# Attention on one core: the causal mask moves from TensorE's matmuls to GpSimd (a select on the exponentials) and VectorE (inside the maximum)

## The chip, the core and the metric

The kernel runs on one core of a Trainium2 chip. A core has TensorE (PE; its weight loads are shown as PEld), VectorE (DVE), ScalarE (ACT), GpSimd (POOL) and SyncE (SP, which issues DMAs here). They run side by side and wait for each other through semaphores. The metric is the device time of one execution in microseconds; less is better.

## The reference

The program is a stack of four pre-normalised layers over x of shape (4, 1024, 256): a Mamba layer, a top-2 mixture of experts, an attention layer, and an expert-choice mixture. The change touches the attention layer alone:

```python
q = _rope((x @ Wqa @ Wqb).reshape(b, s, 16, 16))
kv = (x @ Wkva @ Wkvb).reshape(b, s, 4, 16, 2)      # 4 key-value heads, each serves 4 query heads
...
scores = jnp.einsum('bqhd,bkhd->bhqk', q, k) * scale
causal = jnp.triu(jnp.ones((s, s), dtype=bool), k=1)
scores = jnp.where(causal[None, None], -jnp.inf, scores)
w = jax.nn.softmax(scores, axis=-1)
out = jnp.einsum('bhqk,bkhd->bqhd', w, v).reshape(b, s, E)
return out @ Wout + bout
```

A key that comes after the query (above the diagonal) must get weight zero.

## The kernel before, in words

The attention stage goes through 16 units, one for each batch entry (4) and key-value head (4). A unit has 4 query heads (`j`, 0 to 3) and 8 key blocks of 128 keys (`kb`, 0 to 7; `KB = 8`, `P = 128`). Four things happen in a unit, spread over the engines in an order written out by hand:

- **Maxima, two units ahead.** PE computes scores with the queries as rows (`maxima_scores`, L1633), in 36 pieces for a head group; a piece fills one of two PSUM banks. VectorE takes the row maximum (`take_max`, L1781) and frees the bank. Where a part of the piece lies on the diagonal, PE adds the mask with one more matmul of 128 columns, identity times mask (L1636). There are 48 parts in a unit, 32 of them with a diagonal. `MAX_SHARE = (7, 7, 6, 5, 4, 4, 1, 2)` says how many pieces go with which key block. VectorE then combines the two halves of a row (`whole`, L1787), PE turns the maxima (L1643), VectorE cuts them into three bfloat16 parts, and they go through DRAM into three more rows of Q, so that the next scores come out with the maximum subtracted.
- **Scores, transposed.** PE computes scores with the keys as rows (`scores_t`, L1686) for one key block and one head, and adds the mask with a matmul of 128 columns (L1688), 32 in a unit. ScalarE takes the exponential into `attn_pt` (L1760). Two score buffers alternate between even and odd heads, so scores 2 of a block wait for exponential 0, and scores 0 of the next block for exponential 2.
- **Weighing V.** `weigh_v` (L1705, in two halves) multiplies the exponentials of a block with V, after the next block's scores 0 and 1. `attn_pt` has two buffers, for even and odd key blocks. ScalarE copies the finished unit out (`copy_out`, L1749), within the next unit's block 0.
- **Projection.** In the units that follow the end of a batch entry ("out"), PE also transposes the outputs and multiplies them with Wout; VectorE adds the result to X.

Per key block PE's order is: scores 0, scores 1, first half of L1705 for the block before, second half, scores 2, scores 3, with the maxima pieces (and turns, and projection) in between.

The kinds of units are "first" (1), "mid" (10), "out" (3), "late" (1) and "last" (1); late and last have no maxima to make. In front of them stands a fill that makes the maxima of the first two units, with PE and VectorE alone. `units(...)` unrolls the first and the last ones and loops over the batch entries between them (`fori`).

GpSimd has little to do in this stage: it copies V of the first batch entry (L1610), adds the bias `bout` to all of X in one instruction (L1612), and copies V of the next batch entry when a unit has been weighed (L1616). VectorE starts with a memset of three rows of K (L1770), a cast of the identity to bfloat16 (L1771) and a cast of the mask (L1773); PE waits for all three (`consts`).

Of the kernel before, what the change touches and what calls it, by code (L numbers as in the profile page):

```python
# [1236 lines left out]
BIG = -1e30  # L1237

# [264 lines left out]
def attention_weights(n, g):  # L1503
    mask_f = n.sb("mask_f", [P, 2, P])
    w_out = n.sb("w_out", [P, KC, DM])
    bout = n.sb("bout", [P, DM])
    loads = Loads(n, "attn", [(mask_f[:, :, :], g["c_mask"].rearrange("p (a b) -> p a b", a=2)),
                              (w_out[:, :, :], g["wout"].rearrange("(k p) c -> p k c", p=P)),
                              (bout[:, :], g["bout"][None, :].to_broadcast([P, DM]))])
    return mask_f, w_out, bout, loads  # L1510


def attention(nc, g, v_all, q_dram, k_dram, m_dram, weights):
    with ExitStack() as ctx:
# [25 lines left out]
        o_step = n.sem("o_step")  # L1540
        block = ctx.enter_context(nc.Block())
# [5 lines left out]
        def units(fori, fill_unit, unit, ending):  # L1547
# [7 lines left out]
            with fori(0, BATCH - 1) as b:  # L1555
# [4 lines left out]
                unit(b + 1, 0, "out", b * per_batch + k, k % 2)  # L1560
            at += (BATCH - 1) * per_batch
# [46 lines left out]
        def _(pool):  # L1608
            for kv in range(NKV):
                pool.tensor_copy(V[:, kv, :, :], v_all[:, 0:KB, kv, :]).then_inc(v_made, 1)  # L1610
            loads.wait(pool)
            pool.tensor_tensor(X[:, :, :], X[:, :, :], bout[:, None, :].to_broadcast([P, NT, DM]), ALU.add).then_inc(x_biased, 1)  # L1612
            with pool.Fori(0, BATCH - 1) as b:
                for kv in range(NKV):
                    pool.wait_ge(pv_done, KB * (b * NKV + kv + 1))
                    pool.tensor_copy(V[:, kv, :, :], v_all[:, bass.ds((b + 1) * KB, KB), kv, :]).then_inc(v_made, 1)  # L1616

        @block.tensor
        def _(pe):
            loads.wait(pe)  # L1620
            pe.wait_ge(consts, 3)

            def maxima_scores(mb, mkv, e, k, bank):
# [6 lines left out]
                for tile, part, at, width in bankful(i):  # L1630
                    k0 = part * BANK
                    diagonal = (tile + 1) * P - k0 <= BANK
                    mm = pe.matmul(PS[:, bank, at:at + width], Q[0:KR, mkv, j, tile * P:(tile + 1) * P],  # L1633
                                   K[0:KR, mkv, k0:k0 + width], start=True, stop=not diagonal, skip_group_check=True)
# [40 lines left out]
            def scores_t(b, kv, kb, j, skip):  # L1675
# [8 lines left out]
                for i, at in enumerate(range(0, width, BANK)):  # L1684
                    wd = min(BANK, width - at)
                    mm = pe.matmul(PS[:, b0 + i, 0:wd], K[:, kv, kb * P:(kb + 1) * P], Q[:, kv, j, kb * P + at:kb * P + at + wd],  # L1686
                                   start=True, stop=i > 0, skip_group_check=True)
                mm2 = pe.matmul(PS[:, b0, 0:P], ident_b[:, :], mask[:, 1, :], start=False, stop=True, skip_group_check=True)  # L1688
# [757 lines left out]
```

## Time and profile before

| what | us |
|---|---|
| median of 3 runs (3064.15 to 3067.4) | 3065.36 |
| the profiled execution's own time | 3070.39 |
| its span, first to last instruction | 3068.4 |
| attention: fill, maxima of two units | 62.2 |
| a mid unit / an out unit / the late unit | 34.0 / 48.9 / 28.1 |
| PE busy over the span | 2399.6 |
| DVE busy over the span | 1995.2 |
| GpSimd busy over the span | 1265.6 |

The span is what the hardware profiler saw of one execution; the time of that execution is 2 us longer, and it lies 5 us above the median of the unprofiled runs. Busy times of engines overlap. PE's busy time contains the latency of matmuls that follow each other in a pipeline, so that it overstates how full PE is.

### The profile page before, as it was taken

How to read it: one execution, taken by the hardware profiler on the slowest of the kernel's cores; microseconds unless marked ns; L12 is line 12 of the kernel's file. 1: busy time of each engine (PE TensorE's matmuls, PEld its weight loads, DVE VectorE, ACT ScalarE, POOL GpSimd, SP SyncE). 2: the span in 40 equal slices, each digit the busy share in tenths (PEclk: the TensorE clock that was granted, in tenths of full speed). 3: DMA queues.
4: the chain of work that ended last, by engine and by line, in shares of the span. 5: the costliest groups of instructions: out<-in, count | busy, mean ns of one | idle time of the engine just before them, and what ended most of it. 6: DMA issues, size and time to landing. Idle time of an engine off the chain costs nothing. (4 is left out here: it accounts for less than half of the span.)

```text
span 3068.4 us, 36222 instructions
## 1 busy us (share of the span) xinstructions
PE 2399.6 (78%) x10411; PEld 1261.6 (41%) x10413; DVE 1995.2 (65%) x2898; ACT 1028.3 (34%) x1511; POOL 1265.6 (41%) x696
## 2 busy tenths in 40 slices
PE   6676377777777877389994669999999733999998
PEld 3222132333333333256773313444444321666666
DVE  6888899999999998643333787868686265121110
ACT  3554333333333332212222605646465420211111
POOL 0334688888888887046651320000000001233332
PEclk9877688988988999689996859999999855999999
DMA  3333612313214110644433331202020032232322
GB/s 109 132 119 111 223 52 96 124 42 115 90 41 147 59 41 14 215 105 65 65 60 77 103 39 29 42 18 40 18 39 2 4 110 77 59 72 62 82 60 30
DMA packets 141562, 228.91 MB, mean 75 GB/s; under 512 B 25536, under 2 KB 89600, under 8 KB 141120
## 3 DMA queue, kind: packets, MB, share of 16 engines
q1 hardware_dynamic: 115312, 191.23, 20.0%
q0 software_dynamic: 26112, 35.96, 7.3%
q8 instruction: 72, 1.18, 0.2%
q14 instruction: 66, 0.54, 0.1%
HBM read 149.81 MB, written 77.34 MB: 74 GB/s over the span
## 5 line engine op out<-in xcount | busy, mean ns | idle before, releaser
L788 POOL TENSOR_TENSOR scan_hC<-scan_h,scan_c_all 128x1024 f32<-128x1024 f32 x256 | 612.2, 2404 | 108.3 <-DVE scan_h L717 106.5
L634 PE MATMUL banks<-scan_hC,all_ident 128*128 128x512 f32 x1024 | 534.1, 656 | 1.7 <-POOL scan_hC L788 1.7
L717 DVE TENSOR_TENSOR_SCAN scan_h<-scan_dA,banks 128x1024 f32<-128x1024 f32 x192 | 438.9, 2286 | 17.6 <-ACT scan_dA L687 1.6
L1760 ACT ACTIVATE attn_pt<-banks 128x256 f32<-128x256 f32 (+7 forms) x512 | 314.3, 651 | 333.8 <-PE banks L1688 329.6
L687 ACT ACTIVATE scan_dA<-scan_dt,mamba_a_neg 128x1024 f32<-128x1024 f32 x192 | 220.7, 1150 | 416.1 <-DVE scan_h L717 412.6
L1781 DVE TENSOR_REDUCE attn_m_lo<-banks 128x1 f32<-128x512 f32 (+3 forms) x512 | 288.1, 587 | 79.3 <-PE banks L1636 53.6
L624 PE MATMUL banks<-mamba_bc_parts,scan_pick 96*128 (+1 forms) x384 | 137.0, 444 | 242.6 <-DVE scan_h L717 206.9
L634 PEld LDWEIGHTS banks<-scan_hC,all_ident 128*128 128x128 f32 x1024 | 217.2, 212 | 206.6 <-issue 180.0
L1633 PE MATMUL banks<-attn_K,attn_Q 96*128 96x512 bf16 (+3 forms) x768 | 248.2, 357 | 44.9 <-DVE attn_mask L1773 27.4
L2250 DVE TENSOR_TENSOR ffn_y<-banks,ffn_gates 128x512 f32<-128x512 f32 x32 | 22.1, 692 | 358.6 <-PE banks L2149 351.8
L705 DVE TENSOR_TENSOR banks<-scan_du,banks 128x1024 f32<-128x1024 f32 x192 | 232.0, 1208 | 3.2 <-DMA scan_du<-scratch_du 3.2
L1686 PE MATMUL banks<-attn_Q,attn_K 99*128 99x512 bf16 (+3 forms) x768 | 209.3, 335 | 25.6 <-ACT attn_pt L1760 12.0
L2149 PE MATMUL banks<-ffn_w,ffn_hT 128*128 128x256 f32 x1024 | 228.6, 380 | 0.0
L2133 PE MATMUL banks<-ffn_xgT,ffn_w 128*128 128x512 f32 x512 | 228.5, 599 | 0.0
L2086 POOL DMA_INDIRECT out<-ffn_y,ffn_ids x64 | 101.0, 1578 | 296.7 <-DVE ffn_y L2250 287.0
L1616 POOL COPY attn_V<-attn_v_all 128x256 f32 x12 | 4.8, 402 | 505.2 <-PE banks L1705 505.2
L2149 PEld LDWEIGHTS banks<-ffn_w,ffn_hT 128*128 128x128 f32 x1024 | 191.9, 190 | 28.5 <-issue 4.3
L624 PEld LDWEIGHTS banks<-mamba_bc_parts,scan_pick 96*128 96x128 bf16 x384 | 31.6, 106 | 401.3 <-DVE scan_h L717 306.3
L2075 POOL DMA_INDIRECT ffn_xg<-scratch_xn_rows,ffn_ids x64 | 62.8, 981 | 307.1 <-DVE ffn_ids L2235 284.3
L1705 PE MATMUL banks<-attn_pt,attn_V 128*32 128x512 f32 (+3 forms) x1536 | 162.9, 499 | 1.7 <-issue 0.7
L775 POOL TENSOR_TENSOR scan_dBu<-scan_du,scan_b_all 128x1024 f32<-128x1024 f32 x64 | 150.9, 2358 | 11.6 <-DMA scan_b_all<-scratch_bc 11.6
L1633 PEld LDWEIGHTS banks<-attn_K,attn_Q 96*128 96x128 bf16 x768 | 76.6, 101 | 190.4 <-DVE attn_m_lo L1781 65.4
(267 smaller groups left out, 3814.8 us busy)
## 6 DMA issues: line engine op xcount, KB each, us to landing
scan_c_all<-scratch_bc SPq DMA_DIRECT2D x64, 512.0 KB, 4.8
ffn_w<-in_e_w SPq DMA_DIRECT2D x16, 1024.0 KB
attn_Q<-scratch_q SPq DMA_DIRECT2D x96, 128.0 KB
scratch_z<-front_zs SPq DMA_DIRECT2D x8, 1024.0 KB
scratch_x<-front_xc SPq DMA_DIRECT2D x8, 1024.0 KB
scratch_dt<-front_dt SPq DMA_DIRECT2D x8, 1024.0 KB
scratch_du<-front_du SPq DMA_DIRECT2D x8, 1024.0 KB
scan_dt<-scratch_dt SPq DMA_DIRECT2D x16, 512.0 KB, 6.2
```

What stands on the lines that cost most here:

```text
L624: mm = pe.matmul(PS[:, (s % 2) * HALVES + i, :], pick[:, s, :], bc_parts[:, bass.ds(b * SEQ + i * BANK, BANK)], start=True, stop=True)
L634: mm = pe.matmul(PS[:, YB + i, :], ident[:, :], hC[:, s % NHC, i * BANK:(i + 1) * BANK], start=s == 0, stop=s == NST - 1, skip_group_check ...
L687: act.activation(to, dt[:, m % 2, :], ACT.Exp, scale=a_neg[:, m, s:s + 1]).then_inc(dA_done, 1)
L705: dve.tensor_tensor(pair_of(s), du[:, m % 2, :], pair_of(s), ALU.mult).then_inc(dve_bu, 1)
L717: dve.tensor_tensor_scan(h[:, s % 2, :], decay, drive, 0.0, ALU.mult, ALU.add).then_inc(scanned, 1)
L788: pool.tensor_tensor(hC[:, s % NHC, :], h[:, s % 2, :], c_all[:, s, :], ALU.mult).then_inc(hC_done, 1)
L1633: mm = pe.matmul(PS[:, bank, at:at + width], Q[0:KR, mkv, j, tile * P:(tile + 1) * P], K[0:KR, mkv, k0:k0 + width], start=True, stop=not d ...
L1686: mm = pe.matmul(PS[:, b0 + i, 0:wd], K[:, kv, kb * P:(kb + 1) * P], Q[:, kv, j, kb * P + at:kb * P + at + wd], start=True, stop=i > 0, sk ...
L1760: act.activation(pt[:, kb % 2, j, 0:width], PS[:, SB_ + (j % 2) * 2:SB_ + (j % 2) * 2 + 2, :].rearrange("p a n -> p (a n)")[:, 0:width], A ...
L1781: op = dve.tensor_reduce(dst, PS[:, bank, at:at + width], AX, ALU.max)
L2133: mm = pe.matmul(PS[:, HB + (hp % 2) * 2 + i, :], w1[:, s, k, (2 * hp + i) * P:(2 * hp + i + 1) * P], xgT[:, pr, k, :], start=k == 0, stop ...
L2149: mm = pe.matmul(PS[:, YB + z, hf * DM:(hf + 1) * DM], hT[:, pr, c, j * P:(j + 1) * P], w2[:, s, c, :], start=c == 0, stop=c == HC - 1, sk ...
```

## The change

PE no longer adds masks. For the maxima, VectorE adds a mask and takes the maximum in one pass over the piece (`tensor_tensor_reduce`, the parts with a diagonal; the mask of [128, 512] is zero but for its last 128 columns); it writes the masked scores back into the bank and the maximum beside. For the transposed scores, ScalarE takes the exponential of everything, and GpSimd then sets the elements above the diagonal to zero: `affine_select` on 128 x 4 x 128 elements of `attn_pt`, one for each key block, in place, after the block's four exponentials (`pt_made`). L1705 now waits for this select (`future_cut`) instead of the exponentials. The casts of identity and mask go. On GpSimd the bias add now stands behind the selects of the first unit, and the order of GpSimd and of VectorE is written out over all batch entries instead of looping.

The parts of the diff stand in the order GpSimd, PE (`maxima_scores`, `scores_t`, `weigh_v`), VectorE (the start, `take_max`, the loop).

```diff
+def cut_future(w):
+    for kb in range(KB):
+        pool.wait_ge(pt_made, w * GH * KB + (kb + 1) * GH)
+        own = pt[:, kb % 2, :, 0:P]
+        pool.affine_select(own, own, pattern=[[0, GH], [1, P]], compare_op=ALU.is_ge, fill=0.0, base=0,
+                           channel_multiplier=-1).then_inc(future_cut, 1)
+cut_future(0)
 pool.tensor_tensor(X[:, :, :], X[:, :, :], bout[:, None, :].to_broadcast([P, NT, DM]), ALU.add).then_inc(x_biased, 1)
-with pool.Fori(0, BATCH - 1) as b:
+for b in range(BATCH):
     for kv in range(NKV):
-        pool.wait_ge(pv_done, KB * (b * NKV + kv + 1))
-        pool.tensor_copy(V[:, kv, :, :], v_all[:, bass.ds((b + 1) * KB, KB), kv, :]).then_inc(v_made, 1)
+        w = b * NKV + kv
+        if w:
+            cut_future(w)
+        if b < BATCH - 1:
+            pool.wait_ge(pv_done, KB * (w + 1))
+            pool.tensor_copy(V[:, kv, :, :], v_all[:, (b + 1) * KB:(b + 2) * KB, kv, :]).then_inc(v_made, 1)
...
-                    if diagonal:
-                        mm = pe.matmul(PS[:, bank, at + width - P:at + width], ident_b[:, :], mask[:, 0, :],
-                                       start=False, stop=True, skip_group_check=True)
...
-                mm2 = pe.matmul(PS[:, b0, 0:P], ident_b[:, :], mask[:, 1, :], start=False, stop=True, skip_group_check=True)
-                mm2.then_inc(st_made, 1)
+                mm.then_inc(st_made, 1)
...
-                    pe.wait_ge(pt_made, w * GH * KB + (kb + 1) * GH)
+                    pe.wait_ge(future_cut, w * KB + kb + 1)
...
-            dve.tensor_copy(ident_b[:, :], ident[:, :]).then_inc(consts, 1)
             loads.wait(dve)
-            dve.tensor_copy(mask[:, :, :], mask_f[:, :, :]).then_inc(consts, 1)
-            dve.wait_ge(consts, 3)
...
-                    op = dve.tensor_reduce(dst, PS[:, bank, at:at + width], AX, ALU.max)
+                    src = PS[:, bank, at:at + width]
+                    if (tile + 1) * P - part * BANK <= BANK:
+                        op = dve.tensor_tensor_reduce(src, src, mask[:, BANK - width:BANK], 1.0, LOWEST, ALU.add, ALU.max, dst)
+                    else:
+                        op = dve.tensor_reduce(dst, src, AX, ALU.max)
...
-            units(dve.Fori, fill_unit, unit, ending)
+            units(None, fill_unit, unit, ending)
```

GpSimd's rows from the start of the stage, before (AFFINE_SELECT does not occur there; the L1616 rows stand in a loop):

```order
L1610 COPY attn_V<-attn_v_all 128x256 x4
L1612 TENSOR_TENSOR all_X<-all_X,attn_bout 128x8192
L1613 UNCONDITIONAL_BRANCH
L1613 ISA
L1616 ISA
L1616 COPY attn_V<-attn_v_all 128x256
```

And of the change, at the same place (L1618, L1630 and L1638 are the copies and the bias add, L1626 the select; the ISA row is a reload of GpSimd's function library):

```order
L1618 COPY attn_V<-attn_v_all 128x256 x4
L1626 ISA
L1626 AFFINE_SELECT attn_pt<-attn_pt 128x4x128 x8
L1630 TENSOR_TENSOR all_X<-all_X,attn_bout 128x8192
L1638 COPY attn_V<-attn_v_all 128x256
L1626 AFFINE_SELECT attn_pt<-attn_pt 128x4x128 x8
L1638 COPY attn_V<-attn_v_all 128x256
```

The bias add now stands between the eight selects of the first unit and those of the second.

VectorE's rows from the start of the stage into the fill, before:

```order
L1770 MEMSET attn_K 3x4096
L1771 CAST attn_ident_b<-all_ident 128x128
L1773 CAST attn_mask<-attn_mask_f 128x256
L1781 TENSOR_REDUCE attn_m_lo<-banks 128x1 x6
L1781 TENSOR_REDUCE attn_m_hi<-banks 128x1
```

And of the change (L1797 is the fused pass, shown by its PSUM output's size; L1799 the plain reduce):

```order
L1787 MEMSET attn_K 3x4096
L1797 ISA banks,attn_m_lo<-banks,attn_mask 128x128
L1797 ISA attn_m_lo 128x1
L1797 ISA banks,attn_m_lo<-banks,attn_mask 128x384
L1797 ISA attn_m_lo 128x1
L1797 ISA banks,attn_m_lo<-banks,attn_mask 128x512
L1797 ISA attn_m_lo 128x1
L1799 TENSOR_REDUCE attn_m_lo<-banks 128x1 x2
```

The two casts are gone, and each fused pass is followed by an instruction of its own that writes the 128x1 result.

## Rows read from the trace of the kernel before

**Rows 1.** Busy time per stretch: us, each engine, PE's granted clock, DMA, GB/s.

```profile
1765.00:1775.00 10.00, 0.00 (x0) 0.00 (x0) 9.09 (x2) 1.25 (x1) 10.00 (x5) 0.50 0.91 128
1784.00:1846.20 62.20, 47.60 (x162) 14.32 (x163) 50.64 (x103) 0.00 (x0) 0.00 (x0) 0.50 0.08 11
2104.20:2138.20 34.00, 33.07 (x267) 14.62 (x266) 26.97 (x58) 20.33 (x34) 0.40 (x1) 1.00 0.15 31
2034.20:2070.10 35.90, 35.10 (x267) 15.22 (x266) 26.89 (x56) 20.48 (x33) 0.40 (x1) 0.94 0.09 20
```

**Rows 2.** Timeline, PE: a mask matmul and the next; start, us.

```profile
2132.23 0.22 PE L1688 MATMUL banks<-attn_mask,attn_ident_b 128*128 128x128 bf16 x1
2132.29 0.27 PE L1633 MATMUL banks<-attn_K,attn_Q 96*128 96x256 bf16 x1
```

**Rows 3.** Timeline, a mid unit, blocks 2 and 6: last exponential, first L1705.

```profile
2120.47 0.80 ACT L1760 ACTIVATE attn_pt<-banks 128x768 f32<-128x768 f32 x1
2122.05 0.16 PEld L1705 LDWEIGHTS banks<-attn_pt,attn_V 128*32 128x32 f32 x8 [0.27 <-issue]
2135.31 0.38 ACT L1760 ACTIVATE attn_pt<-banks 128x256 f32<-128x256 f32 x1
2136.18 0.16 PEld L1705 LDWEIGHTS banks<-attn_pt,attn_V 128*32 128x32 f32 x8 [0.26 <-issue]
```

**Rows 4.** Timeline, the late unit, blocks 1 and 6: the same.

```profile
2378.75 0.91 ACT L1760 ACTIVATE attn_pt<-banks 128x896 f32<-128x896 f32 x1
2380.20 0.16 PEld L1705 LDWEIGHTS banks<-attn_pt,attn_V 128*32 128x32 f32 x8 [0.16 <-issue]
2396.10 0.38 ACT L1760 ACTIVATE attn_pt<-banks 128x256 f32<-128x256 f32 x1
2396.75 0.16 PEld L1705 LDWEIGHTS banks<-attn_pt,attn_V 128*32 128x32 f32 x8
```

**Rows 5.** Timeline, the start of the stage.

```profile
1766.38 17.42 POOL L1612 TENSOR_TENSOR all_X<-all_X,attn_bout 128x8192 f32<-128x8192 f32 x1
1769.38 14.50 DVE L1771 CAST attn_ident_b<-all_ident 128x128 bf16<-128x128 f32 x1
1783.80 0.28 DVE L1773 CAST attn_mask<-attn_mask_f 128x256 bf16<-128x256 f32 x1
1784.18 0.27 PE L1633 MATMUL banks<-attn_K,attn_Q 96*128 96x128 bf16 x1 [27.45 <-DVE attn_mask L1773]
```

**Rows 6.** Timeline, end of unit 0: last exponentials, then unit 1's first L1705.

```profile
1882.42 0.45 ACT L1760 ACTIVATE attn_pt<-banks 128x128 f32<-128x128 f32 x2 [0.73 <-PE banks L1688]
1889.15 0.15 PEld L1705 LDWEIGHTS banks<-attn_pt,attn_V 128*32 128x32 f32 x5 [0.32 <-issue]
```

**Rows 7.** Groups on GpSimd (count, busy, mean ns), and ACT handing to GpSimd.

```profile
L1616 POOL COPY attn_V<-attn_v_all 128x256 f32 x12 | 4.8, 402 | 505.2 <-PE banks L1705 505.2
L474 POOL TENSOR_TENSOR front_lw<-front_lw,front_relu 128x512 f32<-128x512 f32 x32 | 53.8, 1710 | 214.7 <-ACT front_lw L394 214.7
...
1745.35 0.23 ACT L1357 ACTIVATE attn_v_all<-banks 128x64 f32 x1
1745.74 1.58 POOL L1420 TENSOR_TENSOR proj_turned<-proj_qk,attn_sin 128x640 f32<-128x640 f32 x1 [5.12 <-ACT attn_v_all L1357]
```

**Rows 8.** Timeline, an out unit, block 4: last exponential, first L1705.

```profile
2168.28 0.60 ACT L1760 ACTIVATE attn_pt<-banks 128x512 f32<-128x512 f32 x1
2171.96 0.14 PEld L1705 LDWEIGHTS banks<-attn_pt,attn_V 128*32 128x32 f32 x6 [0.23 <-issue]
```

**Rows 9.** Groups on VectorE, and two reads in a row from the timeline.

```profile
L1781 DVE TENSOR_REDUCE attn_m_lo<-banks 128x1 f32<-128x512 f32 x20 | 13.4, 687 | 1.8 <-PE banks L1633 1.4 <-PE banks L1636 0.4
L2250 DVE TENSOR_TENSOR ffn_y<-banks,ffn_gates 128x512 f32<-128x512 f32 x32 | 22.1, 692 | 358.6 <-PE banks L2149 351.8 <-issue 6.7
L1787 DVE TENSOR_TENSOR attn_m_lo<-attn_m_lo,attn_m_hi 128x16 f32<-128x16 f32 x16 | 2.8, 175 | 0.5
...
2125.85 0.76 DVE L1781 TENSOR_REDUCE attn_m_hi<-banks 128x1 f32<-128x128 f32 x2
```

More of the change, by code:

```diff
@@ L1237 @@
 BIG = -1e30
+LOWEST = -3e38
 def project_weights(n, g):
@@ L1503, in attention_weights @@
 def attention_weights(n, g):
-    mask_f = n.sb("mask_f", [P, 2, P])
+    mask = n.sb("mask", [P, BANK])
     w_out = n.sb("w_out", [P, KC, DM])
     bout = n.sb("bout", [P, DM])
-    loads = Loads(n, "attn", [(mask_f[:, :, :], g["c_mask"].rearrange("p (a b) -> p a b", a=2)),
+    loads = Loads(n, "attn", [(mask[:, :], g["c_mask"]),
                               (w_out[:, :, :], g["wout"].rearrange("(k p) c -> p k c", p=P)),
                               (bout[:, :], g["bout"][None, :].to_broadcast([P, DM]))])
-    return mask_f, w_out, bout, loads
+    return mask, w_out, bout, loads
 def attention(nc, g, v_all, q_dram, k_dram, m_dram, weights):
@@ L1516, in attention @@
         PS, X, ident = g["PS"], g["X"], g["ident"]
-        mask_f, w_out, bout, loads = weights
-        mask = n.sb("mask", [P, 2, P], BF16)
-        ident_b = n.sb("ident_b", [P, P], BF16)
+        mask, w_out, bout, loads = weights
         Q = n.sb("Q", [KM, NKV, GH, SEQ], BF16)
@@ L1554, in units, with rest_of @@
             at += pieces_of("first")
-            with fori(0, BATCH - 1) as b:
+            def rest_of(b):
                 k = at
@@ L1560, in units @@
                 unit(b + 1, 0, "out", b * per_batch + k, k % 2)
+            if fori is None:
+                for b in range(BATCH - 1):
+                    rest_of(b)
+            else:
+                with fori(0, BATCH - 1) as b:
+                    rest_of(b)
             at += (BATCH - 1) * per_batch
@@ L1631, in maxima_scores @@
                     k0 = part * BANK
-                    diagonal = (tile + 1) * P - k0 <= BANK
                     mm = pe.matmul(PS[:, bank, at:at + width], Q[0:KR, mkv, j, tile * P:(tile + 1) * P],
-                                   K[0:KR, mkv, k0:k0 + width], start=True, stop=not diagonal, skip_group_check=True)
-                    if diagonal:
-                        mm = pe.matmul(PS[:, bank, at + width - P:at + width], ident_b[:, :], mask[:, 0, :],
-                                       start=False, stop=True, skip_group_check=True)
+                                   K[0:KR, mkv, k0:k0 + width], start=True, stop=True, skip_group_check=True)
                 mm.then_inc(piece_made, 1)
@@ L1686, in scores_t @@
                     mm = pe.matmul(PS[:, b0 + i, 0:wd], K[:, kv, kb * P:(kb + 1) * P], Q[:, kv, j, kb * P + at:kb * P + at + wd],
-                                   start=True, stop=i > 0, skip_group_check=True)
-                mm2 = pe.matmul(PS[:, b0, 0:P], ident_b[:, :], mask[:, 1, :], start=False, stop=True, skip_group_check=True)
-                mm2.then_inc(st_made, 1)
+                                   start=True, stop=True, skip_group_check=True)
+                mm.then_inc(st_made, 1)
             def weigh_v(b, kv, kb, half):
@@ L1780, in take_max @@
                     dst = m_hi[:, mkv % 2, j, tile - 4:tile - 3] if part else m_lo[:, mkv % 2, j, tile:tile + 1]
-                    op = dve.tensor_reduce(dst, PS[:, bank, at:at + width], AX, ALU.max)
+                    src = PS[:, bank, at:at + width]
+                    if (tile + 1) * P - part * BANK <= BANK:
+                        op = dve.tensor_tensor_reduce(src, src, mask[:, BANK - width:BANK], 1.0, LOWEST, ALU.add, ALU.max, dst)
+                    else:
+                        op = dve.tensor_reduce(dst, src, AX, ALU.max)
                 op.then_inc(piece_read, 1)
```

5 lines of the change are left out of this document (3 added, 2 removed).

## The prediction

> **What bounds the kernel now.** The change touches one stage, attention, which the program enters at about 1765 us and leaves at 2438 us of the 3068 us span. I read the stretches first: a fill of 62.2 us in which only maxima are made, with TensorE's clock granted at 0.50 and VectorE busy 50.64 us, and then units (one key-value head of one batch entry each). A plain unit lasts 34.0 us at clock 1.00, with PE busy 33.07, DVE 26.97, ACT 20.33 and GpSimd 0.40 [rows 1]. There are 16: 11 of this kind (10 "mid" and the "first"), 3 "out" units of about 49 us that carry the output projection, and a "late" and a "last" one of 28 us without maxima.
>
> PE's busy time overstates it. In the order of time a mask matmul is shown with 0.22 us, but the next matmul starts 0.06 us after it [rows 2]: matmuls are pipelined, so one that goes is worth 0.06 us of PE at the full clock, and about 0.11 at half.
>
> What paces a unit is a ring. Each of its 8 key blocks goes: PE makes scores 2 and 3, ACT takes their exponentials, PE makes the next block's scores 0 and 1, then multiplies the exponentials with V (L1705). From the end of a block's last exponential to the start of its L1705 there is 0.78 us at block 2 and 0.49 at block 6 of a plain unit; blocks 3 to 5, read in the same way, give 0.65, 0.86 and 0.33, blocks 0, 1 and 7 give 0.99, 1.34 and 2.06 [rows 3]. The late unit has 0.54 at block 1 falling to 0.27 at block 6 (0.54, 0.49, 0.43, 0.38, 0.32, 0.27) [rows 4]. This gap is the only room for whatever is put between exponential and L1705.
>
> The start of the stage is held by something else. GpSimd adds a bias to all of X from 1766.38 for 17.42 us, to 1783.80; a cast on VectorE (L1771) that starts at 1769.38 takes 14.50 us and ends at 1783.88; PE's first matmul follows at 1784.18 [rows 5].
>
> **The change part by part.**
> *Casts gone, start earlier: -9 us.* Nothing of VectorE then waits for that add. The first scores need Q and K of one head: 6 x (128 + 32) KB = 983 KB, and the DMA engines move 128 GB/s from 1765 to 1775 [rows 1], so they are in at about 1773 to 1775 (estimate from that row). PE starts at 1775 instead of 1784.
>
> *The bias add moves: +14 us, and +2.* GpSimd now zeroes unit 0's exponentials first, then adds, then copies V, then zeroes unit 1's. Behind the add waits the first zeroing of unit 1, behind that PE's L1705, and behind that everything. Unit 0's last exponential ends at 1882.87, unit 1's first L1705 starts at 1889.15 [rows 6], 6.3 us later. After: 0.16 (handing over) + 0.75 (select) + 17.42 + 0.40 (V copy) + 0.75 + 0.10 = 19.6 us, so 13.3 us are lost. If VectorE's small combine (L1787) falls behind the start of the add and is held as the cast was, DVE's last work of unit 1's start is held too, and nearly the whole add shows, 18 us. I take 14. PE then restarts cold: after the loop's turn, where PE also idles, the clock averages 0.94 and a unit takes 35.90 instead of 34.00 us [rows 1], hence +2.
> The row shows the cast held by the add. The Trainium skill, "SBUF — State Buffer", section "Who interferes with whom", says that VectorE in a two-port mode, or with two inputs in SBUF, is fully blocked by a GpSimd instruction that got there first. By it L1787 would be held as well and the term would be 18 instead of 14 if L1787 came second.
>
> *GpSimd's select: the price that is unknown.* AFFINE_SELECT over 128 x 512 does not occur. From below: a copy of 256 elements takes 0.40 us; from above: a two-input add of 512 elements takes 1.71 [rows 7]. It has one input and one output, so it is nearest to the copy; two of them would be 0.80, one launch less is somewhat under that: I take 0.75. ACT to GpSimd costs 0.16 (1745.58 to 1745.74) [rows 7], and handing on to PE 0.10, as from the cast's end at 1784.08 [rows 5]. So L1705 starts no earlier than 1.0 us after the last exponential. In a plain unit blocks 2 to 6 then lose 0.22 + 0.35 + 0.14 + 0.67 + 0.51 = 1.9 us. In the late unit 6.0 - 2.4 = 3.6; in the last one 0.95 more, since its block 7 has almost no gap. Behind a late L1705 on PE stand the next maxima and scores 2 and 3, so VectorE and ACT get their work later by as much.
> The rows bracket the select between 0.40 and 1.71. The Trainium skill, "GPSIMD Engine Reference", section "Performance pitfalls for Q7 kernels", gives a compare-and-select body 2.03 cycles per element, unless it is unrolled twice. At its 1.2 GHz that is 0.87 us plus a launch, say 1.05 (an estimate from that page); the sum would then be +55 instead of +28. No run here shows a select.
>
> *Mask matmuls gone: -1.0 us per plain unit.* 64 of them at 0.055 are 3.5 us of PE, but only those between one L1705 and the next block's exponentials shorten the ring: one per block in scores 2, and some 10 of the 32 in the maxima there. In the out units PE is the pace at blocks 2 to 6 (3.1 us of gap at block 4 [rows 8]), so the select hides there, and some 38 masks count: -2 us each, -6. Late and last: -0.45 each.
>
> *The masked maximum: +0.7 us per plain unit.* The fused pass over 512 columns should take what reduce (0.69) and a two-input pass from PSUM (0.69) take [rows 9]. But the order shows a second instruction behind each, which writes the 128x1 result: 512 more on VectorE. From below: two reads of 128 and 384 take 0.76 where one of 512 takes 0.69, so 0.07 each; from above: a small operation by itself, 0.18 [rows 9]. I take 0.10: 3.2 us per unit. VectorE has 7 us idle there; it sets the pace only in blocks 0 and 1, where 13 of the 32 stand, half of it on the ring. In the fill it is 6.4 us against 11.6 idle, and PE gives back 0.11 per mask: between -3 and +6, I take +2.
>
> *At nothing:* the reload row (L1626 ISA) before the first select, since GpSimd waits there through the fill; unrolling on DVE and GpSimd, which wait at the loop's turn for PE anyhow.
>
> *Sum:* -9 + 14 + 2 + 2 + 11 x 1.6 (1.9 - 1.0 + 0.7) - 6 + 7 (3.1 and 4.0) = +28 us. On the profiled execution's 3070.4 that is 3098; its time lies 5 us above the median, so on 3065.4 it is **3093 us**.
>
> **The rivals.**
> 1. *The select is slow.* At the 2.13 ns per element of the bias add (17.42 us over 8192) with a launch, it takes 1.2 us, and L1705 waits 1.46. Plain units then lose 4.8 - 0.3 = 4.5, late and last 15 together, out units gain only 0.8: +70, 3135. At the upper bound of 1.71 it is about +125. For it: a compare and an index per element. Against it: one input.
> 2. *The select is so cheap that it is covered.* At 0.40 L1705 waits 0.66; plain units lose 0.5 and gain it back: +3 in all, no change. Against it: twice the copy's elements.
> 3. *Faster.* PE is the real pace, so each of the masks returns its 0.055. PE busy 33.07 of 34.0 speaks for it; ACT and PE waiting for each other in nearly every block speaks against it. Plain units 1.9 - 3.5 + 0.7 = -0.9 (-10 in all), out units -3.5 (-10), late and last +5, fill -3, start and bias add +6: -13, 3052. It decides when more than about 50 of a unit's 64 masks lie on the ring.
>
> **How the numbers follow.** Forecast 0.53, rival 1 0.20, rival 2 0.12, rival 3 0.15. A measurement of this kernel tells 0.2%, 6 us, from no change. So faster 0.15, same 0.12, slower 0.73. The range of 3056 to 3150 takes in the forecast, rival 2, rival 1 to a select of about 1.4 us and the weaker half of rival 3; the forecast's own range is 3072 to 3120.
>
> **What would show it.** PE's first attention matmul at about 1775; a hole of 13 to 18 us on PE, ACT and DVE around 1890, under GpSimd's add; L1705 released by GpSimd at blocks 2 to 6, with a select near 0.75 us; late units of 31 us instead of 28; plain units near 35.6. The prediction is wrong if the select is off by some tenths (each 0.1 us is worth about 7 us over the stage), if the result's own instruction on VectorE takes much more than 0.1, or if the hole isn't there.

## The result, and the profile after

The changed kernel took 3081.43 us (median of 5 runs, 3076.83 to 3084.11), the kernel before 3066.58 in the same comparison: a ratio of 1.0049, with a 95% interval of 1.0035 to 1.0063. It is slower by 15 us; 3093 was forecast.

The profiled execution of the changed kernel is its fastest one (3076.83), that of before lies 3.8 us above its median, so that the two traces differ by 6.5 us of span (3074.9 and 3068.4) and not by 15. What the traces can say is where the time inside the attention stage moved. From VectorE's memset to the end of the last exponential the stage took 660.3 us before and 671.2 after. The table splits these 10.8 us; a unit is counted from its first exponential to the next unit's first.

| stretch | before | after | difference |
|---|---|---|---|
| memset to PE's first matmul | 18.31 | 9.36 | -8.95 |
| first matmul to first exponential (fill) | 63.16 | 61.84 | -1.32 |
| units 0 and 1 | 70.21 | 89.56 | +19.35 |
| the nine other plain units | 310.56 | 311.56 | +1.00 |
| three out units | 142.54 | 138.74 | -3.80 |
| late and last unit | 55.55 | 60.09 | +4.54 |

The windows of the changed kernel answer to [rows 1]: the fill, unit 1, unit 2 (a plain one), the late and the last unit.

```profile
1772.43:1834.27 61.84, 44.04 (x101) 8.71 (x102) 52.81 (x166) 0.00 (x0) 0.00 (x0) 0.50 0.26 34
1870.66:1923.83 53.17, 33.87 (x203) 11.62 (x202) 45.20 (x89) 20.31 (x34) 22.46 (x10) 0.80 0.13 20
1923.83:1957.99 34.16, 30.73 (x203) 10.62 (x202) 27.84 (x89) 20.17 (x34) 5.49 (x10) 1.00 0.19 32
2374.13:2403.89 29.76, 22.09 (x154) 6.55 (x153) 2.59 (x9) 19.87 (x34) 5.10 (x9) 1.00 0.01 2
2403.89:2434.23 30.34, 23.96 (x150) 6.36 (x148) 1.36 (x4) 19.97 (x33) 4.55 (x8) 0.89 0.00 1
```

The plain unit has lost 64 matmuls and 2.3 us of PE's busy time, VectorE has 0.9 us more, GpSimd 5.1 more, and the unit is as long as before (34.16 for 34.02). Unit 1 is the odd one: 53.17 us, with 45.20 us of VectorE and 22.46 of GpSimd, and the clock at 0.80.

The start, in order of time, which answers to [rows 5]: PE's first matmul now ends its wait with a load of K, 9.4 us after the memset, and not with a cast.

```profile
1763.08 3.47 DVE L1787 MEMSET attn_K<- 3x4096 bf16 x1 [5.99 <-PEq L1257]
1772.43 1.01 PE L1654 MATMUL banks<-attn_K,attn_Q 96*128 96x128 bf16 x3 [18.49 <-DMA attn_K<-scratch_k]
```

The passage from unit 0 to unit 1, in order of time: GpSimd, then VectorE, then PE.

```profile
1869.68 0.64 POOL L1626 TENSOR_SCALAR_AFFINE_SELECT attn_pt<-attn_pt 128x512 f32<-128x512 f32 x1 [2.17 <-ACT attn_pt L1777]
1870.29 17.43 POOL L1630 TENSOR_TENSOR all_X<-all_X,attn_bout 128x8192 f32<-128x8192 f32 x1
...
1870.50 17.25 DVE L1805 TENSOR_TENSOR attn_m_lo<-attn_m_lo,attn_m_hi 128x16 f32<-128x16 f32 x1
1887.67 0.29 DVE L1797 CUSTOM_DVE_ANT_0 banks<-banks,attn_mask 128x128 f32<-128x128 f32 x1
1887.88 0.14 DVE L1797 DVE_READ_ACCUMULATOR2_ANT attn_m_lo<- 128x1 f32 x1
1887.88 0.59 DVE L1797 CUSTOM_DVE_ANT_0 banks<-banks,attn_mask 128x384 f32<-128x384 f32 x1
...
1871.52 0.38 PE L1654 MATMUL banks<-attn_K,attn_Q 96*128 96x512 bf16 x1
1888.59 0.61 PE L1654 MATMUL banks<-attn_K,attn_Q 96*128 96x512 bf16 x1 [16.69 <-DVE attn_m_lo L1797]
1889.13 0.65 PE L1722 MATMUL banks<-attn_pt,attn_V 128*32 128x128 f32 x8
```

The bias add (L1630) starts 0.21 us before VectorE's combine (L1805), which takes 0.175 us elsewhere [rows 9] and 17.25 here: it ends with the add. PE fills its last free bank at 1871.5, and gets the next one 16.69 us later, from VectorE. L1722 (L1705 of before) has its zeroed exponentials at 1870.32 and stands behind that wait on PE. So it is VectorE that PE waits for here, not the select.

A place where the select does bind, block 5 of unit 2, in order of time (the last exponential; the select; then PE's weight load for L1722). The same block before is the gap of 0.33 us that the prediction gives beside [rows 3].

```profile
1951.93 0.49 ACT L1777 ACTIVATE attn_pt<-banks 128x384 f32<-128x384 f32 x1
...
1952.49 0.64 POOL L1626 TENSOR_SCALAR_AFFINE_SELECT attn_pt<-attn_pt 128x512 f32<-128x512 f32 x1 [2.76 <-ACT attn_pt L1777]
1953.18 0.16 PEld L1722 LDWEIGHTS banks<-attn_pt,attn_V 128*32 128x32 f32 x8 [0.61 <-POOL attn_pt L1626]
```

0.07 us after the exponential the select starts, it takes 0.64, and 0.05 later PE goes on: 0.76 in all. The groups give the mean of all 128 selects and of the fused passes (ns behind the busy time), which answer to [rows 7, 9].

```profile
L1626 POOL TENSOR_SCALAR_AFFINE_SELECT attn_pt<-attn_pt 128x512 f32<-128x512 f32 x128 | 81.5, 637 | 536.1 <-ACT attn_pt L1777 536.1
L1797 DVE CUSTOM_DVE_ANT_0 banks<-banks,attn_mask 128x512 f32<-128x512 f32 x128 | 90.7, 708 | 17.8 <-PE banks L1654 17.0
```

### The profile page after: what moved, and what is told of

It is laid out like the page before. It is cut to its first block and busy times, and to the rows that moved or that the text cites. A ratio compares the mean times of both kernels' runs of the same rounds, so it can differ in the third digit from the quotient of the medians.

```text
span 3074.9 us, 34286 instructions
## 1 busy us (share of the span) xinstructions
PE 2357.0 (77%) x9387; PEld 1190.2 (39%) x9389; DVE 2013.4 (65%) x3408; ACT 1025.7 (33%) x1511; POOL 1347.1 (44%) x824
## 3 DMA queue, kind: packets, MB, share of 16 engines
q8 instruction: 64, 1.05, 0.1%
## 5 line engine op out<-in xcount | busy, mean ns | idle before, releaser
L1626 POOL TENSOR_SCALAR_AFFINE_SELECT attn_pt<-attn_pt 128x512 f32<-128x512 f32 x128 | 81.5, 637 | 536.1 <-ACT attn_pt L1777 536.1
L1654 PE MATMUL banks<-attn_K,attn_Q 96*128 96x512 bf16 (+3 forms) x768 | 237.7, 361 | 74.8 <-DVE attn_m_lo L1797 23.5
L1797 DVE CUSTOM_DVE_ANT_0 banks<-banks,attn_mask 128x128 f32<-128x128 f32 (+3 forms) x512 | 242.0, 516 | 81.0 <-PE banks L1654 80.1
L1799 DVE TENSOR_REDUCE attn_m_lo<-banks 128x1 f32<-128x512 f32 x256 | 174.3, 689 | 24.1 <-PE banks L1654 22.5
L1722 PE MATMUL banks<-attn_pt,attn_V 128*32 128x512 f32 (+3 forms) x1536 | 165.1, 505 | 13.7 <-POOL attn_pt L1626 9.9
L1654 PEld LDWEIGHTS banks<-attn_K,attn_Q 96*128 96x128 bf16 x768 | 68.7, 100 | 254.8 <-DVE attn_m_hi L1797 69.4
```

The costliest lines, as they stand in the source:

```text
L1797: op = dve.tensor_tensor_reduce(src, src, mask[:, BANK - width:BANK], 1.0, LOWEST, ALU.add, ALU.max, dst)
L1799: op = dve.tensor_reduce(dst, src, AX, ALU.max)
```

## The experiments

Each was measured beside the kernel before on the same chip. "Ratio" is the time over that of before there, with its 95% interval. "Stage" is the trace's time from VectorE's memset to the end of the last exponential, one profiled execution; "plain" is a plain unit at clock 1.00 (for the doubled selects one at 0.93). The medians carry the run-to-run spread of the whole program, so that causes are read from stage and unit.

| kernel | median us | ratio | stage | plain |
|---|---|---|---|---|
| before | 3066 to 3067 | 1 | 660.3 | 34.02 |
| the change | 3081.4 | 1.0049 (1.0035 to 1.0063) | 671.2 | 34.16 |
| 1 add in front | 3057.7 | 0.9977 (0.9966 to 0.9987) | 654.0 | 34.14 |
| 2 before, casts on GpSimd | 3056.0 | 0.9965 (0.9951 to 0.9979) | 651.1 | 34.02 |
| 3 VectorE's half | 3046.2 | 0.9938 (0.9924 to 0.9951) | 639.2 | 33.32 |
| 4 GpSimd's half | 3076.3 | 1.0038 (1.0025 to 1.0051) | 667.9 | 34.83 |
| 5 no selects | 3027.9 | 0.9880 (0.9865 to 0.9896) | 627.1 | 32.46 |
| 6 double selects | 3151.2 | 1.0279 (1.0265 to 1.0293) | 740.2 | 39.62 |
| 7 selects in two parts | 3044.0 | 0.9931 (0.9918 to 0.9945) | 639.5 | 33.38 |
| 8 hybrid | 3040.3 | 0.9916 (0.9903 to 0.9930) | 635.1 | 33.17 |
| 9 hybrid, two parts | 3038.0 | 0.9908 (0.9893 to 0.9923) | 633.3 | 32.83 |
| 10 plain maximum | 3033.1 | 0.9896 (0.9881 to 0.9911) | 628.7 | 33.01 |
| 11 add after the combine | 3078.0 | 1.0038 (1.0025 to 1.0052) | 671.3 | 34.15 |
| 12 hybrid, plain maximum | 3026.1 | 0.9871 (0.9854 to 0.9887) | 621.9 | 32.48 |

The theory: the place of the bias add costs 19 us and the freed start gives back 9; what the masks did on PE and what select and fused pass do instead nearly cancel in a plain unit. The rivals: the selects themselves cost the time, or the fused passes do.

### 1. The bias add back in front

```diff
 loads.wait(pool)
+pool.tensor_tensor(X[:, :, :], X[:, :, :], bout[:, None, :].to_broadcast([P, NT, DM]), ALU.add).then_inc(x_biased, 1)
 ...
 cut_future(0)
-pool.tensor_tensor(X[:, :, :], X[:, :, :], bout[:, None, :].to_broadcast([P, NT, DM]), ALU.add).then_inc(x_biased, 1)
```

> The changed kernel with the bias add of X put back in front of the first select, everything else as in the change. Theory (the add's place costs, not the masks): unit 1's first duration falls from 53.2 to about 36.2 us less cold clock, the hole of 19 us goes, PE still starts about 9 us after the memset because no cast waits for the add any more: 3081 - 18 = about 3063, some 4 us below the kernel before. Rival A (the fused pass reads the mask from SBUF beside the bank, and is held by the add as the cast was): the hole goes, but the start is at 18 us after the memset again: about 3072. Rival B (the select and the fused pass cost the time, the hole would be filled from elsewhere): 3078 or more.

It came to 3057.7, below the kernel before. Unit 1 takes 34.14 us. The rows below, from the order of time, are GpSimd's add, VectorE's first fused passes beside it and, last, VectorE's combine at the end of unit 0.

```profile
1762.15 17.44 POOL L1620 TENSOR_TENSOR all_X<-all_X,attn_bout 128x8192 f32<-128x8192 f32 x1
...
1771.72 0.30 DVE L1797 CUSTOM_DVE_ANT_0 banks<-banks,attn_mask 128x128 f32<-128x128 f32 x1 [6.60 <-PE banks L1654]
1772.04 0.08 DVE L1797 DVE_READ_ACCUMULATOR2_ANT attn_m_lo<- 128x1 f32 x1
1772.04 0.56 DVE L1797 CUSTOM_DVE_ANT_0 banks<-banks,attn_mask 128x384 f32<-128x384 f32 x1
...
1867.87 0.18 DVE L1805 TENSOR_TENSOR attn_m_lo<-attn_m_lo,attn_m_hi 128x16 f32<-128x16 f32 x1
```

The fused passes run at their usual length in the middle of the add (1762.15 to 1779.6): with the scores in PSUM and only the mask in SBUF they are not held. Rival A falls, and so does rival B. The whole excess of the change was the add's place.

### 2. The kernel before, with its casts on GpSimd

```diff
-dve.tensor_copy(ident_b[:, :], ident[:, :]).then_inc(consts, 1)
-dve.tensor_copy(mask[:, :, :], mask_f[:, :, :]).then_inc(consts, 1)
-dve.wait_ge(consts, 3)
 ...
+pool.tensor_copy(ident_b[:, :], ident[:, :]).then_inc(consts, 1)
+pool.tensor_copy(mask[:, :, :], mask_f[:, :, :]).then_inc(consts, 1)
 pool.tensor_tensor(X[:, :, :], X[:, :, :], bout[:, None, :].to_broadcast([P, NT, DM]), ALU.add).then_inc(x_biased, 1)
```

> The kernel before, with the two casts (identity, mask) made by GpSimd ahead of its bias add instead of by VectorE; nothing of the change. Theory (the start is held by the cast that waits for the add): PE's first matmul comes 9 us after the memset instead of 18, the rest stays: 3066.6 - 9 = about 3058, so below the changed kernel by 23 us and below the changed kernel with its add in front by about 5. Rival (the loads of Q and K end the wait at about the same time as the cast, or the fill is slowed by the add beside it): 3064 or more.

3056.0. In order of time:

```profile
1764.73 3.47 DVE L1772 MEMSET attn_K<- 3x4096 bf16 x1 [5.99 <-PEq L1256]
1765.21 0.29 POOL L1612 CAST attn_ident_b<-all_ident 128x128 bf16<-128x128 f32 x1
1765.81 17.43 POOL L1614 TENSOR_TENSOR all_X<-all_X,attn_bout 128x8192 f32<-128x8192 f32 x1
1774.24 0.27 PE L1635 MATMUL banks<-attn_K,attn_Q 96*128 96x128 bf16 x1 [18.63 <-DMA attn_K<-scratch_k]
```

The cast of the identity that took 14.50 us on VectorE [rows 5] takes 0.29 on GpSimd, ahead of the add. PE starts 9.5 us after the memset. So the whole change with its add in front stands where the old masks with a free start stand: 3057.7 and 3056.0, with intervals that overlap. By the stage it is 654.0 and 651.1 us, but in that trace of experiment 1 units 5 and 6 ran at a granted clock of 0.87 and took 37.25 and 37.10 us, where the same two took 35.04 and 34.02 in experiment 2.

### 3 and 4. Each half of the change alone

Both have the casts of experiment 2. Number 3 keeps the matmul that masks the transposed scores and has no select; number 4 keeps the matmul that masks the maxima and the plain reduce. In number 3 the order of VectorE and GpSimd is written out as in the change; number 4 writes out GpSimd's and lets VectorE loop.

> VectorE's half of the change alone, on a free start: the fused pass for the maxima, the transposed scores still masked by PE, no select; the two casts on GpSimd ahead of the add. Compared with the kernel before with its casts on GpSimd. Theory (the read of the accumulator overlaps the next pass, some 0.05 us each): fill -1.3, out units about -0.5 each, plain units -0.2: 3 to 5 us below it, about 3054. Rival (512 reads of 0.14 us on VectorE each delay a bank): plain units +0.7, 8 to 10 us above it, about 3067.

> GpSimd's half of the change alone, on a free start: the select on the exponentials, no mask in the transposed scores; the maxima still masked by PE and reduced by the plain pass; the two casts on GpSimd ahead of the add. Compared with the kernel before with its casts on GpSimd. Theory (a select is on the ring in the late and last unit, +4.5, and at three blocks of a plain unit, +0.3 to +0.5 less some masks): 7 to 10 us above it, about 3067. Rival (the select is covered in all plain units and the masks return PE time): no more than 3 us above it, about 3060.

VectorE's half came to 3046.2 and GpSimd's to 3076.3; both went further than the theory, to either side. A plain unit of each, by windows (VectorE's half first, then GpSimd's, each in a fence of its own):

```profile
1871.16:1904.48 33.32, 31.83 (x235) 12.81 (x234) 28.02 (x89) 20.25 (x34) 0.40 (x1) 1.00 0.22 33
```

```profile
1872.82:1907.65 34.83, 31.99 (x234) 12.51 (x233) 26.78 (x57) 20.19 (x33) 5.47 (x10) 1.00 0.21 31
```

Against 34.02 the first is 0.70 shorter and the second 0.81 longer; the two together give the 34.14 of experiment 1 to within 0.01. The change is two edits of opposite sign in one. That the order of VectorE and GpSimd loops in 2 and is written out in 3 does not explain the gain: the plain unit between the last out unit and the late one stands outside the loop in both, at a clock of 1.00, and it too fell, from 34.43 to 33.55 us (its windows, experiment 2 first).

```profile
2325.85:2360.28 34.43, 33.12 (x266) 14.48 (x264) 27.02 (x57) 20.37 (x33) 0.00 (x0) 1.00 0.01 3
```

```profile
2314.29:2347.84 33.55, 31.80 (x234) 12.62 (x232) 28.15 (x89) 20.45 (x34) 0.00 (x0) 1.00 0.01 2
```

The medians add less neatly (-9.8 and +20.3 against +1.7); by the stage it is -11.9 and +16.8 against +2.9.

### 5 and 6. No select, and two

Number 5 is experiment 1 without selects (the lines of `cut_future` go): L1705 waits for the exponentials, and the weights above the diagonal are left in. Number 6 does each select twice.

```diff
-pe.wait_ge(future_cut, w * KB + kb + 1)
+pe.wait_ge(pt_made, w * GH * KB + (kb + 1) * GH)
```

```diff
-    pool.affine_select(own, own, ...).then_inc(future_cut, 1)
+    for twice in (half_cut, future_cut):
+        pool.affine_select(own, own, ...).then_inc(twice, 1)
+        if twice is half_cut:
+            pool.wait_ge(half_cut, w * KB + kb + 1)
```

> The changed kernel with its bias add in front, and no select at all: the second product waits for the exponentials, so that the weights above the diagonal are left in. It gives the price of the 128 selects against the changed kernel with its add in front (3057.7). Theory (the ring: each 0.76 us between last exponential and L1705 that binds is paid, in plain units too): late and last unit fall from 29.7 and 30.3 to about 27.6 and 27.0, plain units from 34.15 to about 32.8, out units by about 0.5: 11 x 1.35 + 5.4 + 1.5 = 22 less, about 3036. Rival (in plain units the select is covered, and only the units without maxima pay): 6 less, about 3052.

> The changed kernel with its bias add in front, and each select done twice, the second after the first: L1705 may start some 0.7 us later (0.64 and a hand-over) than with one, 1.46 us after the last exponential, which is also what the rival of a slow select was priced at. Theory (ring): plain units lose 0.7 at blocks 2, 3 and 5 and some 0.3 at four others, +3.3; late and last +10 together; out units +1: 36 + 10 + 3 = 49 more than 3057.7, about 3107. Rival (a late L1705 is made up for within the unit, by later blocks' slack): half of that or less in the plain units, about 3085.

Without selects 3027.9, 30 us less, beyond the theory's 22. A plain unit and the last unit:

```profile
1863.30:1895.75 32.45, 30.37 (x203) 10.65 (x202) 27.82 (x89) 20.09 (x33) 0.40 (x1) 1.00 0.22 34
2358.73:2385.43 26.70, 20.93 (x150) 6.14 (x148) 1.36 (x4) 19.87 (x33) 0.00 (x0) 1.00 0.00 1
```

A plain unit falls from 34.14 to 32.46: the selects cost there too, 1.68 us per unit. Read as in [rows 3], the eight gaps of a plain unit show how:

```
from the last exponential to L1705, us      block 0     1     2     3     4     5     6     7
before                                         0.99  1.34  0.77  0.65  0.85  0.32  0.49  2.06
no mask on PE, no select (5)                   0.98  1.25  0.66  0.59  1.03  0.27  0.45  2.00
one select (the change)                        1.14  1.25  0.76  0.76  1.15  0.76  1.15  2.00
```

The select binds at blocks 2, 3 and 5. Block 6 has grown by 0.70 as well, though its select ended 0.44 before L1705 started: there PE comes late from its earlier waits. The differences of the last two lines sum to 1.74.

With two selects the time was 3151.2, far over the theory's 3107. Two windows (a plain unit and the late one):

```profile
1873.49:1913.11 39.62, 32.53 (x202) 10.94 (x201) 28.61 (x90) 20.19 (x33) 10.59 (x18) 0.93 0.18 27
2428.41:2465.85 37.44, 26.57 (x154) 7.17 (x153) 2.83 (x9) 19.97 (x33) 10.20 (x17) 0.82 0.01 2
```

Where the select binds, L1705 starts 1.46 us after the last exponential, as expected, and a plain unit is 5.3 to 7.6 us longer, not 3.3. The granted clock, 1.00 with one select, is 0.93 here and 0.87 in most later plain units (41.17 us). The gaps of the unit above grow by 3.36 us in blocks 0 to 5, which is about the expected price, and by 1.90 in blocks 6 and 7. Block 7's gap of 2.98 us is not the select's: experiment 1, with one select, has the same 2.98 in a plain unit at a clock of 0.87, and 2.00 at 1.00. So the price of a longer select is not a straight line: the wait itself and then the slower clock.

### 7. The select in two parts

```diff
-pool.wait_ge(pt_made, w * GH * KB + (kb + 1) * GH)
-own = pt[:, kb % 2, :, 0:P]
-pool.affine_select(own, own, pattern=[[0, GH], [1, P]], ...).then_inc(future_cut, 1)
+for j0, j1 in ((0, 3), (3, 4)):
+    pool.wait_ge(pt_made, w * GH * KB + kb * GH + j1)
+    own = pt[:, kb % 2, j0:j1, 0:P]
+    op = pool.affine_select(own, own, pattern=[[0, j1 - j0], [1, P]], ...)
+op.then_inc(future_cut, 1)
```

> The changed kernel with its bias add in front, and each select in two: heads 0 to 2 after the third exponential, head 3 after the fourth. The first one runs beside the fourth exponential, and only a 128x128 select stands behind it. Theory (the path is last exponential, hand-over, select): 0.76 falls to about 0.45; late and last -0.3 at 15 blocks, -4.5; plain units -0.5 (blocks 2, 3, 5), -5.5: about 3048. Rival (a select costs mostly its launch, so that two are as long as one, or twice as many instructions get in each other's way): 3057 or more.

3044.0, 14 us below experiment 1 and 4 below the theory. By groups:

```profile
L1628 POOL TENSOR_SCALAR_AFFINE_SELECT attn_pt<-attn_pt 128x384 f32<-128x384 f32 x128 | 66.9, 523 | 465.9 <-ACT attn_pt L1779 465.9
L1628 POOL TENSOR_SCALAR_AFFINE_SELECT attn_pt<-attn_pt 128x128 f32<-128x128 f32 x128 | 37.7, 294 | 17.9 <-ACT attn_pt L1779 17.0
```

Together they are longer than one select (0.82 us for 0.64), but only 0.29 stands behind the fourth exponential, and L1705 starts 0.41 after it where that binds. Where the fourth exponential is short, the first part ends after it: at blocks 5 to 7 of the last unit the gap is 0.51, 0.61 and 0.72. A plain unit takes 33.38.

### 8 and 9. Each block with the cheaper mask

VectorE's half everywhere; the select at the blocks with room for it, the matmul at the others. Number 9 has the select in two parts, and at more blocks.

```diff
+SELECTED = {"first": (0, 1, 4, 7), "mid": (0, 1, 4, 7), "out": tuple(range(KB)), "late": (0, 7), "last": (0,)}
...
+SELECTED = {"first": (0, 1, 2, 3, 4, 7), "mid": (0, 1, 2, 3, 4, 7), "out": tuple(range(KB)), "late": (0, 1, 2, 7), "last": (0, 1, 2)}
```

> VectorE's half of the change in every unit; GpSimd's half only where the gap between last exponential and L1705 was wider than 0.76 us in the kernel before: blocks 0, 1, 4 and 7 of plain units, all of the out units, 0 and 7 of the late and 0 of the last one. Elsewhere PE masks the transposed scores. The casts are GpSimd's, ahead of the add in front. Theory (the select costs only where it binds, and a mask that goes there gives PE back its time): plain units 0.3 below VectorE's half alone (33.3), out units 1 below (46.8): 6 us below it, about 3040. Rival (with the masks gone the gaps shrink, so that the select binds there too): as VectorE's half alone or slower, 3046 to 3052.

> VectorE's half of the change in every unit, and the select in two parts (heads 0 to 2, then head 3) wherever the kernel without selects left L1705 a gap of 0.5 us or more: blocks 0 to 4 and 7 of plain units, all of the out units, 0, 1, 2 and 7 of the late and 0 to 2 of the last unit; PE masks the rest. The casts are GpSimd's, ahead of the add in front. Theory (a split select reaches L1705 about 0.41 us after the last exponential where the third one has long ended): plain units from 33.17 to about 32.7, late and last about 0.3 less: 5 us below the version with whole selects at blocks 0, 1, 4 and 7 (3040.3), about 3035. Rival (at blocks 2 and 3 the first part ends after the fourth exponential, so that the split one binds as well): 3040 or more.

Number 8 gave the 3040.3 that was expected. But a plain unit fell by 0.15 (to 33.17) and not by 0.3, and the stage by 4.1 us and not by 6, so that the number came nearer than its reasons. Number 9 has plain units of 32.83, but its first unit and its late one ran at clocks of 0.84 and 0.94, and its median of 3038.0 can't be told from number 8's; the 5 us were not shown.

### 10. The price of the fused pass

VectorE's half (3) with the plain reduce in all parts: the mask is left out of the maximum.

```diff
-src = PS[:, bank, at:at + width]
-if (tile + 1) * P - part * BANK <= BANK:
-    op = dve.tensor_tensor_reduce(src, src, mask[:, BANK - width:BANK], 1.0, LOWEST, ALU.add, ALU.max, dst)
-else:
-    op = dve.tensor_reduce(dst, src, AX, ALU.max)
+op = dve.tensor_reduce(dst, PS[:, bank, at:at + width], AX, ALU.max)
```

> VectorE's half of the change (masks of the transposed scores on PE, no select), with the plain maximum in place of the fused pass: the mask is left out of the maximum. It gives the price of fused pass and accumulator read against VectorE's half (3046.2; plain units 33.32, fill 61.7). Theory (0.04 to 0.05 us per fused pass on VectorE's queue, 1.4 to 1.6 per unit, of which the part in blocks 0 and 1 shows): plain units 0.3 less, fill 3 less: 7 us below, about 3039. Rival A (VectorE has room for it in a unit, and in the fill PE at half clock sets the pace): no more than 2 us below, 3044 to 3046. Rival B (each read delays its bank by its whole 0.14 us): plain units 1 us less, fill 9 less, some 20 us below, 3026.

3033.1, 13 us below VectorE's half. Fill and plain unit by windows:

```profile
1770.96:1829.47 58.51, 44.98 (x102) 8.84 (x103) 50.20 (x102) 0.00 (x1) 8.97 (x1) 0.50 0.28 36
1864.24:1897.25 33.01, 31.81 (x235) 12.72 (x234) 26.59 (x58) 20.25 (x33) 0.40 (x1) 1.00 0.22 33
```

The fill is 3.15 us shorter than the 61.66 of experiment 3 and a plain unit 0.31, both as the theory said; the out units (137.9 for 140.3 in all) gave 2.4 more, which it left out. VectorE's busy time in a plain unit falls by 1.43 us: a fused pass and its read together cost 0.045 more than a plain reduce.

### 11. The add behind the combine

```diff
 cut_future(0)
+pool.wait_ge(m_whole, 3)
 pool.tensor_tensor(X[:, :, :], X[:, :, :], bout[:, None, :].to_broadcast([P, NT, DM]), ALU.add).then_inc(x_biased, 1)
```

> The changed kernel as it is, with one wait more: GpSimd's bias add, still behind the selects of the first unit, starts only when VectorE has made the combine of that unit's maxima (L1805). Theory (the hole is the combine, held 17.25 us by the add that started 0.2 us ahead of it): VectorE goes on with the maxima of block 0, and the hole of 19 us falls to the 13 to 14 that the selects and the V copy of the next unit, which stand behind the add, still cost: about 3076 in place of 3081. Rival A (what shows is the select behind the add, the combine is held beside it): the add only starts later, hole of 19 or 20 us, 3081 to 3083. Rival B (another pass of VectorE, with the mask in SBUF or of the cut, is held in the combine's place): the same as rival A, with a long row elsewhere on VectorE.

In order of time: GpSimd, VectorE, PE.

```profile
1870.72 17.46 POOL L1631 TENSOR_TENSOR all_X<-all_X,attn_bout 128x8192 f32<-128x8192 f32 x1 [0.18 <-DVE attn_m_lo L1806]
1888.13 0.40 POOL L1639 COPY attn_V<-attn_v_all 128x256 f32<-128x256 f32 x1
1888.49 0.68 POOL L1626 TENSOR_SCALAR_AFFINE_SELECT attn_pt<-attn_pt 128x512 f32<-128x512 f32 x1
...
1875.99 12.28 DVE L1820 CAST attn_m_parts<-attn_m_rest 32x128 bf16<-32x128 f32 x1
...
1889.22 1.94 PE L1723 MATMUL banks<-attn_pt,attn_V 128*32 128x512 f32 x8 [13.26 <-POOL attn_pt L1626]
```

The combine, now first, takes 0.18 us. Some 5 us later the add holds VectorE again, in a cast from SBUF to SBUF that takes 0.21 elsewhere and 12.28 here (rival B's long row), while PE waits 13.26 us for the select behind the add. Unit 1 fell from 53.17 to 50.19 us, but unit 2 ran at a clock of 0.87 and took 37.24 for 34.16: the stage is as long as before the edit (671.3), and nothing shows in the time. So both paths lead through the add. Held VectorE explains the 16.69 us of the change, and with that out of the way PE still waits 13.26 us for the select behind the add.

### 12. The masks cheapest everywhere

Number 9 with the maximum of number 10.

> The selects in two parts at the same blocks as in the hybrid with split selects (3038), and the plain maximum of the run before, with the mask left out of the maximum: each row is shifted by a maximum over all columns of its diagonal block, which changes the size of the exponentials and not the weights that come out of the division. Theory (the fused pass costs in the fill and at blocks 0 and 1, the selects elsewhere, so that both gains add): fill 58.5 in place of 61.7, plain units 0.3 less, out units some 2 less in all: 3038 - 3 - 3.5 - 2 = about 3029 by the units, 3025 if the whole 13 us between the medians of VectorE's half with and without the fused pass return. Rival (with the masks of the scores gone as well, VectorE is no longer waited for): only the fill gains, 3035.

3026.1, 1.3% below the kernel before. Fill 57.87, plain units 32.48 (0.35 less than in number 9), out units 134.9 in all for 136.8: both gains add, as the theory said. Leaving the mask out of the maximum has a condition that no run here tests: if a hidden score were far above all visible ones of its row, the visible exponentials would shrink towards zero.

## Why the prediction was right, and which terms were off

The direction was right, and so, nearly, were the two terms that decided it: the start gains 9 us and the add in the middle loses twice that. But they were a quarter of the forecast. Of its +28 us they made +7 and all the rest +21, the plain units alone +18; measured in the stage, they make +10.4 and all the rest +0.4. So the sign came out for the smaller of the forecast's two reasons; the larger one, plain units that get longer, did not happen (34.16 us, where 35.6 was named as the sign to look for). The stage shows +10.8; the medians differ by 15, and no trace shows where the other 4 us lie.

| step | forecast | measured | from |
|---|---|---|---|
| start earlier | -9 | -8.95 | table above; experiment 2 |
| bias add in the middle | +14 + 2 | +19.35 | units 0 and 1; experiment 1 |
| fill | +2 | -1.3 | -4.7 masks (2 to 10), +3.2 fused pass (10 to 3) |
| select, per plain unit | +1.9 | +1.68 | 1 against 5 |
| masks gone, per plain unit | -1.0 | -1.87 | -1.01 maxima (2 to 10), -0.86 scores (3 to 5) |
| masked maximum, per plain unit | +0.7 | +0.31 | 10 to 3 |
| a plain unit | +1.6 | +0.12 | sum of the three |
| three out units | -6 | -3.8 | table above |
| late and last | +7 | +4.5 | table above |

- **The start** was right in mechanism and size, and so was its cause (2).
- **The bias add.** The prediction took 14 and named 18 for the case that the combine comes second. It came second by 0.21 us: 17.25 us of VectorE, 16.69 of PE. The 13.3 lost to the select behind the add is near the 13.26 that PE waits for that select in experiment 11, with the combine out of the way; units 0 and 1 together lost 16.0 there against experiment 1 (85.76 for 69.71), with unit 1 at a clock of 0.83. By the rule that the prediction cites from the Trainium skill, "SBUF — State Buffer", section "Who interferes with whom", an operation with two SBUF inputs, or a cast in a two-port mode, waits for a GpSimd instruction that was first, and one with a single SBUF input outside these modes does not. The traces agree three times: the combine, with two SBUF inputs (17.25), the cast of experiment 11 (12.28), and the fused passes, with one SBUF input, that ran beside the add at 0.56 us (1). Which mode the cast ran in no trace shows.
- **The plain units were the mis-sized term**, 11 x 1.6 = 18 us forecast and 11 x 0.12 = 1.3 measured. The step that failed is "only those between one L1705 and the next block's exponentials shorten the ring", some 18 of 64 masks. At 0.055 each, 1.87 us is 34 masks, about half. Rival 3, which counted all 64 (3.5 us), was off by 1.63 on the other side, where the forecast was off by 0.87.
- **The result's own instruction** was taken at 0.10 us. Its row shows 0.14, but the next fused pass starts with it, and fused pass and read together add only 0.045 to VectorE's time over a plain reduce (10).
- **The select** took 0.64 us, not 0.75, and the hand-overs 0.12, not 0.26. With 0.76 the prediction's way of counting gives 0.11 + 0.43 + 0.27 = 0.8 per plain unit; 1.68 was measured, because the gaps had shrunk with the masks and one late L1705 makes the next one late. The 1.9 came near by two errors that cancel. The Trainium skill, "GPSIMD Engine Reference", section "Performance pitfalls for Q7 kernels", led to an estimate of 1.05 us for the select; the trace shows 0.637, and the measurement decides.
- **Late and last**: with 0.76 the count gives 4.56 - 2.43 - 0.45 = 1.7 for the late unit, and 1.65 was measured. The last one lost 2.9 at a granted clock of 0.89.
- **Rival 1** priced L1705 at 1.46 us after the exponential with +70 over before; experiment 6, with the add in front, is 85 over before, although the 70 held 16 for the add. It had the wait of 1.46 us right and left out the clock, which in experiment 6 fell to 0.93 and 0.87 in plain units.

## What to carry to other kernels

When work moves to an engine that was nearly idle, look first at what already stands in that engine's queue: here one bias add of 17 us, moved behind eight selects, turned a stage that is 6.3 us shorter without that move (654.0, experiment 1) into one 10.8 us longer. Split such a change into its halves before judging it, since a gain and a loss of the same size read as no effect. And a mask need not be made in one way everywhere: put each kind where the profile shows a gap as wide as its price, and put as little as possible of it behind the event that is waited for.

## What was not expected of the hardware

- A select in place has a start-up of its own: 294, 523 and 637 ns for 128, 384 and 512 elements per partition give, as an estimate, 0.9 ns per element and 0.18 us to start with.
- The accumulator read is shown as 0.14 us, but a fused pass and its read together cost only 0.045 more than a plain reduce (experiment 10 against 3).
- The clock can fall at the end of a plain unit, in one unit and not in another of the same work. These are four windows of experiment 1, from the middle of unit 5 on; unit 6 starts at 2054.34.

```profile
2037.00:2047.00 10.00, 9.21 (x64) 2.87 (x60) 7.33 (x23) 4.91 (x10) 1.27 (x2) 1.00 0.00 0
2047.00:2054.34 7.34, 6.08 (x34) 1.92 (x33) 3.88 (x13) 2.90 (x10) 1.90 (x3) 0.76 0.05 10
2054.34:2064.00 9.66, 9.66 (x46) 3.12 (x46) 7.38 (x26) 6.63 (x7) 1.03 (x2) 0.65 0.62 99
2064.00:2074.00 10.00, 9.54 (x70) 3.79 (x62) 9.33 (x33) 5.61 (x8) 1.27 (x2) 1.00 0.02 4
```

PE, busy 9.21 of 10 us at the full clock (1.00, 2.4 GHz), then waits more (6.08 of 7.34), the clock falls to a mean of 0.76, and the next 10 us run at 0.65, partly at the lower of its two levels (0.50, 1.2 GHz). Unit 6 of that run took 37.10 us where its twins at 1.00 took 34.14, so that such a fall cost 3 us there. Why the clock falls in some of these units and not in others stays open.
